# Attention of three layers: the maximum taken off in SBUF by GpSimd, differences transposed, exp into transposed probabilities

### Which function is being tuned?

```python
# layer 0 (no projections): q from layernorm(x), k and v from ctx, causal taken off by -999999 * mask
weights = softmax(q @ k.T / sqrt(16) - NEG_BIAS * mask)          # per batch and head
out = where(queries_mask, weights @ v, 0)
# layer 1: q = x @ Wq.T, k, v = ctx @ Wk.T, ctx @ Wv.T + bv
mask = triu(ones((256, 256)), k=0); mask[0, 0] = False           # row 0 attends key 0, later rows attend earlier keys
probs = softmax(where(mask, -inf, q @ k.T * scale))
out = (probs @ v) @ Wo.T + bo
# layer 3: q and k of length one, attn_bias of 256 x 256
out = (softmax(l2norm(q) * scale_mul @ l2norm(k).T + attn_bias) @ v) @ Wo + bo
x = x + tanh(g_xattn[layer]) * out
```

### What does the change do?

In layers 0, 1 and 3, VectorE writes rows and maxima as before, into 8 buffers in place of 4. GpSimd then takes the maximum off every row in place (two instructions for a head; the list of heads for ScalarE is empty in all three layers). TensorE transposes the differences, not the probabilities, and one exp of ScalarE reads all blocks from PSUM and writes the transposed probabilities to SBUF; no copy follows. The row sums come from 16 columns of ones beside the values of each head, so the product with the values is 32 rows high for each head and has its own bank half. The result is copied by ScalarE, transposed back (8 blocks for each batch), divided by the row sums by VectorE, and in layers 1 and 3 transposed again (4 blocks) for the output product. Layer 1 leaves out the keys 128 to 255 for the queries 0 to 127: scores, row, difference, one of four transposes, a quarter of exp, a quarter of the value product. GpSimd's ten split operations of a batch now lie between the subtractions, one for each of the steps 1 to 10, and the values of the next batch at steps 12 and 14.

```diff
-RS = 4
+RS = 8
...
-        Ssb = sb("Ssb", [P, RS, TPB, SEQ])
-        Pb = sb("Pb", [P, PS, TPB, SEQ])
+        qgate = sb("qgate", [P, TT])
+        Srow = sb("Srow", [P, RS, TPB, SEQ])
+        Pb = Srow[:, RS - PS:RS, :, :]
         PTb = sb("PTb", [P, TS, TPB, SEQ])
-        nmax = sb("nmax", [P, PS, TPB])
+        nmax = sb("nmax", [P, RS, TPB])
...
+        DIFF_ACT = {0: (), 1: (), 3: ()}
...
+        def keys_of(layer, qt):
+            return P if layer == 1 and qt == 0 else SEQ
...
+        def split_pool(pool, layer, b, n):
...
+            i, w = n // 4, n % 2
+            left = src[w][:, :, bs(b)] if i == 0 else R[:, w]
+            if n == 0:
+                pool.wait_ge(parts_out, b * 32 + nth[layer] * 32 * BATCH)
+                pool.sem_inc(waited_pool, 1)
+            elif n >= 2:
+                pool.wait_ge(split_done, b * 10 + (sb + n - 1))
+                pool.sem_inc(waited_pool, 1)
+            if n % 4 < 2:
+                pool.tensor_copy(S3[:, w, i], left).then_inc(split_done, 1)
+            else:
+                pool.tensor_tensor(R[:, w], left, S3[:, w, i], ALU.subtract).then_inc(split_done, 1)
...
             dve.wait_ge(s.s, b * NH + k + 2)
-            dve.wait_ge(s.p, b * NH + k + 1 - RS + PS)
+            reached(dve, s.t, b, NH, k + 1 - RS)
             dve.sem_inc(waited, 1)
             for qt in range(TPB):
-                ins = dve.tensor_tensor_reduce(Ssb[:, k % RS, qt, :], psum[:, SBANK[k % 2], qt * SEQ:(qt + 1) * SEQ],
-                                               biasL[:, qt, :], -1.0, 3.0e38, ALU.add, ALU.min,
-                                               nmax[:, k % PS, qt:qt + 1])
+                n = keys_of(layer, qt)
+                ins = dve.tensor_tensor_reduce(Srow[:, k % RS, qt, 0:n], psum[:, k % 2, qt * SEQ:qt * SEQ + n],
+                                               biasL[:, qt, 0:n], -1.0, 3.0e38, ALU.add, ALU.min,
+                                               nmax[:, k % RS, qt:qt + 1])
             ins.then_inc(s.sm, 1)
+        def diff_pool(pool, layer, b, k):
+            s = att[layer]
+            b, k = b + k // NH, k % NH
+            pool.wait_ge(s.sm, b * NH + k + 1)
+            pool.sem_inc(waited_pool, 1)
+            for qt in range(TPB):
+                x = Srow[:, k % RS, qt, 0:keys_of(layer, qt)]
+                ins = pool.tensor_scalar(x, x, nmax[:, k % RS, qt:qt + 1], None, ALU.subtract)
+            ins.then_inc(s.dp, 1)
...
+        def trans_pe(pe, layer, b, k):
+            s = att[layer]
+            b, k = b + k // NH, k % NH
+            diffed(pe, layer, b, k)
+            reached(pe, s.p, b, NH, k - 1)
+            at = 0
+            for kt in range(TPB):
+                for qt in range(TPB):
+                    if kt * P >= keys_of(layer, qt):
+                        continue
+                    mm = pe.transpose(psum[:, 2 + k % 2, at:at + P], Srow[:, k % RS, qt, kt * P:(kt + 1) * P],
+                                      ident[:, :])
+                    at += P
+            mm.then_inc(s.t, 1)
+        def expt_act(act, layer, b, k):
+            s = att[layer]
+            b, k = b + k // NH, k % NH
+            act.wait_ge(s.t, b * NH + k + 1)
+            if k % QUAD == 0:
+                reached(act, s.av, b, QUAD, k // QUAD - 1)
+            n = width(layer)
+            act.activation(PTb[:, k % TS, :, :].rearrange("p a t -> p (a t)")[:, 0:n], psum[:, 2 + k % 2, 0:n], ACT.Exp,
+                           scale=1.0 if k in DIFF_ACT[layer] else -1.0).then_inc(s.p, 1)
...
+        def pv_pe(pe, layer, b, r, g):
             s = att[layer]
...
+            pe.wait_ge(s.p, b * NH + QUAD * g + QUAD)
             if g == 0:
...
+                pe.wait_ge(s.v, b * TPB + TPB)
+            if g % 2 == 0:
+                reached(pe, s.oc, b, 2, g // 2 - 1)
             for kt in range(TPB):
                 for j in range(QUAD):
                     k = QUAD * g + j
-                    mm = pe.matmul(psum[32 * j:32 * j + 32, 4, m * SEQ:(m + 1) * SEQ], Vpad[:, kt, HEADS[k], :],
-                                   PTb[:, k % TS, kt, :], start=(n == 0 and kt == 0),
-                                   stop=(n == 1 and kt == TPB - 1))
+                    q0 = P if layer == 1 and kt else 0
+                    p0 = 2 * P if kt else 0
+                    mm = pe.matmul(psum[32 * j:32 * j + 32, 4 + g // 2, g % 2 * SEQ + q0:g % 2 * SEQ + SEQ],
+                                   Vpad[:, r, kt, k, :],
+                                   PTb[:, k % TS, :, :].rearrange("p a t -> p (a t)")[:, p0:p0 + SEQ - q0],
+                                   start=(kt == 0), stop=(kt == TPB - 1), skip_group_check=True)
             mm.then_inc(s.av, 1)
+        def ocopy_act(act, layer, b, half):
+            s = att[layer]
+            act.wait_ge(s.av, b * QUAD + 2 * (half + 1))
+            reached(act, s.ot, b, 1, 0)
+            act.activation(OTs[:, 2 * half:2 * half + 2, :], psum[:, 4 + half, :].rearrange("p (g t) -> p g t", g=2),
+                           ACT.Copy).then_inc(s.oc, 1)
+        def otrans_pe(pe, layer, b):
+            s = att[layer]
+            pe.wait_ge(s.oc, b * 2 + 2)
+            reached(pe, s.fin if layer else s.yn, b, 1, 0)
+            for qt in range(TPB):
+                for g in range(QUAD):
+                    mm = pe.transpose(psum[:, 6 + qt, g * P:(g + 1) * P], OTs[:, g, qt * P:(qt + 1) * P], ident[:, :])
+            mm.then_inc(s.ot, 1)
+        def oview(lo, n):
+            return psum[:, 6:8, :].rearrange("p q (h w) -> p q h w", w=32)[:, :, :, lo:lo + n]
+        def ynorm_dve(dve, layer, b):
+            s = att[layer]
+            dve.wait_ge(s.ot, b + 1)
+            steps_ = 1 if layer else 2
+            dve.reciprocal(rrec[:, :, :].unsqueeze(3), oview(16, 1)).then_inc(s.rr, 1)
+            dve.wait_ge(s.rr, b * steps_ + 1)
+            if not layer:
+                dve.tensor_tensor(rrec[:, :, :], rrec[:, :, :],
+                                  qgate[:, bs(b, TPB)].unsqueeze(2).broadcast_to([P, TPB, NH]), ALU.mult
+                                  ).then_inc(s.rr, 1)
+                dve.wait_ge(s.rr, b * steps_ + 2)
+            for qt in range(TPB):
+                ins = dve.tensor_tensor(xtmp[:, qt, :].rearrange("p (h w) -> p h w", w=16), oview(0, 16)[:, qt],
+                                        rrec[:, qt, :].unsqueeze(2).broadcast_to([P, NH, 16]), ALU.mult)
+            ins.then_inc(s.yn, 1)
+        def ytrans_pe(pe, layer, b):
+            s = att[layer]
+            pe.wait_ge(s.yn, b + 1)
+            for c in range(DC):
+                for qt in range(TPB):
+                    mm = pe.transpose(psum[:, 7, c * SEQ + qt * P:c * SEQ + (qt + 1) * P], xtmp[:, qt, c * P:(c + 1) * P],
+                                      ident[:, :])
+            mm.then_inc(s.yt, 1)
+        def ycopy_act(act, layer, b):
+            s = att[layer]
+            act.wait_ge(s.yt, b + 1)
+            reached(act, s.wo, b, 1, 0)
+            act.activation(YT[:, :, :], psum[:, 7, :].rearrange("p (c t) -> p c t", c=DC), ACT.Copy).then_inc(s.yc, 1)
...
+        OCOPY_AT, OTRANS_AT, YNORM_AT, YTRANS_AT, WO_AT = (12, 4), 5, 6, 8, 10
...
+            if cur if k >= T_LAG else prev:
+                trans_pe(pe, layer, b, k - T_LAG)
+            if k % QUAD == 3 and (cur if k >= T_LAG + QUAD else prev):
+                g = (k - T_LAG - QUAD) // QUAD
+                if g >= 0:
+                    pv_pe(pe, layer, b, r, g)
+                else:
+                    pv_pe(pe, layer, b - 1, 1 - r, QUAD + g)
+            if prev and k == OTRANS_AT:
+                otrans_pe(pe, layer, b - 1)
+            if prev and layer and k == YTRANS_AT:
+                ytrans_pe(pe, layer, b - 1)
+            if prev and layer and k == WO_AT:
                 final_pe(pe, layer, b - 1)
...
         def att_step_act(act, layer, b, pair, r, k, cur, prev):
...
+            if cur if k >= T_LAG else prev:
+                expt_act(act, layer, b, k - T_LAG)
+            if (k - 1) % NH in DIFF_ACT[layer] and (cur if k else prev):
+                diff_act(act, layer, b, k - 1)
+            if prev and k == OCOPY_AT[1]:
+                ocopy_act(act, layer, b - 1, 1)
+            if cur and k == OCOPY_AT[0]:
+                ocopy_act(act, layer, b, 0)
+            if prev and layer and k == YTRANS_AT:
+                ycopy_act(act, layer, b - 1)
...
+        def att_step_pool(pool, layer, b, r, k, cur, prev, later, nxt):
+            if (k - 1) % NH not in DIFF_ACT[layer] and (cur if k else prev):
+                diff_pool(pool, layer, b, k - 1)
+            if later and 1 <= k <= 10:
+                split_pool(pool, layer, b + 2, k - 1)
+            if nxt and k in (12, 14):
+                values_pool(pool, layer, b + 1, 1 - r, (k - 12) // 2)
```

More of the change, by code:

```diff
@@ L213, in __init__ @@
             def __init__(s, n):
[L216 to L222, removed]
+                s.s, s.sm, s.p, s.t, s.av, s.rr = (
```

(217 more changed lines are left out.)

75 lines of the change are left out of this document (24 added, 51 removed).

### Where does the old version spend its time?

One profiled execution on the slowest core, in us unless ns is written; L12 is line 12 of the kernel. 1 busy time (PEld: TensorE's weight loads), 2 busy tenths in 40 slices (PEclk: granted clock), 3 DMA queues, 4 the chain that ended last, 5 costly groups with the idle time before them and its releaser, 6 DMA issues.

```text
span 2879.5 us, 42119 instructions
## 1 busy us (share of the span) xinstructions
PE 2360.3 (82%) x12748; PEld 1730.7 (60%) x12748; DVE 1207.5 (42%) x3600; ACT 1093.2 (38%) x3165; POOL 474.9 (16%) x682
## 2 busy tenths in 40 slices
PE   3757588699999993998898699999996688629993
PEld 2544355555777772666666476678884265518882
DVE  5867688621111114454555521110004588712222
ACT  3966398511111111544454321122222299502220
POOL 2321142040000004000000021000005043041104
PEclk7989799799999996999999889999998899859996
DMA  7661376020444434000000021035552275025553
GB/s 145 112 123 57 56 112 96 31 97 35 153 153 160 169 130 132 1 1 1 1 0 1 20 96 54 5 111 192 191 188 70 41 125 99 0 107 201 182 199 121
DMA packets 134399, 271.45 MB, mean 94 GB/s; under 512 B 14096, under 2 KB 118588, under 8 KB 125696
## 3 DMA queue, kind: packets, MB, share of 16 engines
q1 hardware_dynamic: 115840, 117.65, 19.0%
q0 software_dynamic: 18432, 152.33, 14.2%
HBM read 214.04 MB, written 56.36 MB: 94 GB/s over the span
## 4 chain that ended last, share of the span: by engine, by line
PE 67%; DVE 11%; issue 7%; ACT 7%; DMA 5%; POOL 2%; SPq 1%; DVEq 0%; ACTq 0%; POOLq 0%
PE psum L1629 18%; PE psum L1640 11%; PE psum L1444 7%; PE psum L1458 6%; PE psum L530 4%; ACT Pb L520 4%; PE psum L576 3%; PE psum L945 2%; DVE Ssb L507 2%; PE psum L990 2%; DMA arena<-yrows,Pb 2%; PE psum L1057 2%; PE psum L490 2%; PE psum L1005 2%; DVE PTb L561 2%
## 5 line engine op out<-in xcount | busy, mean ns | idle before, releaser
L1629 PE MATMUL psum<-arena 128*128 128x256 f32 (+1 forms) x2400 | 539.1, 383 | 6.1 <-DMA arena<-in_f3r,Pb 4.2
L1629 PEld LDWEIGHTS psum<-arena 128*128 128x128 f32 (+1 forms) x2400 | 440.0, 187 | 96.5 <-issue 23.2
L520 ACT ACTIVATE Pb<-Ssb,nmax 128x256 f32<-128x256 f32 x768 | 380.8, 498 | 138.0 <-DVE nmax L507 131.4
L1640 PE MATMUL psum<-arena 128*128 128x256 f32 x1504 | 348.2, 384 | 0.0
L507 DVE CUSTOM_DVE_ANT_0 Ssb<-psum,biasL 128x256 f32<-128x256 f32 x768 | 284.9, 418 | 95.1 <-PE psum L490 63.3
L530 PE MATMUL psum<-ident,Pb 128*128 128x128 f32 x2048 | 321.3, 281 | 1.3 <-ACT Pb L520 1.1
L1640 PEld LDWEIGHTS psum<-arena 128*128 128x128 f32 x1504 | 275.4, 190 | 54.5 <-issue 22.3
L1695 DVE TENSOR_TENSOR arena<-arena,psum 128x256 f32<-128x256 f32 x224 | 94.1, 420 | 503.3 <-ACT arena L1673 503.3
L561 DVE COPY PTb<-psum 128x512 f32<-128x512 f32 x368 | 252.0, 685 | 84.5 <-PE psum L530 84.5
L530 PEld LDWEIGHTS psum<-ident,Pb 128*128 128x128 f32 x2048 | 243.8, 144 | 50.1 <-issue 34.1
L490 PE MATMUL psum<-arena 96*128 96x256 bf16 x768 | 154.9, 285 | 127.8 <-DMA arena<-parts 66.4
(11 more groups left out here) (254 smaller groups left out, 2883.9 us busy)
## 6 DMA issues: line engine op xcount, KB each, us to landing
arena<-parts SPq DMA_DIRECT2D x288, 128.0 KB, 5.9
arena<-xrows SPq DMA_DIRECT2D x64, 256.0 KB, 2.8
yrows<-arena SPq DMA_DIRECT2D x64, 256.0 KB, 2.1
parts<-HT SPq DMA_DIRECT2D x32, 384.0 KB, 3.3
parts<-arena SPq DMA_DIRECT2D x16, 384.0 KB, 3.2
xrows<-arena SPq DMA_DIRECT2D x1, 5888.0 KB, 24.7
arena<-in_f2s SPq DMA_DIRECT2D x2, 2180.0 KB, 11.7
arena<-in_w SPq DMA_DIRECT2D x6, 512.0 KB, 3.6
```

Source lines behind the costliest of these rows:

```text
L520: ins = act.activation(Pb[:, k % PS, qt, :], src, ACT.Exp, bias=nmax[:, k % PS, qt:qt + 1], scale=sc, accum_out=acc)
L1629: mm = pe.matmul(psum[0:w, bank + n % 2, 0:GT], wv[:, kc, k * P:k * P + w], XT[:, s, kc, :], start=(kc == 0), stop=(kc == DC - 1))
L1640: mm = pe.matmul(psum[:, 4 + s, t * D:(t + 1) * D], hidT[0:w, k, t * P:(t + 1) * P], d[0:w, k, :], start=(k == 0), stop=(k == nf - 1))
```

### How fast was the old version?

| | before |
|---|---|
| runs | 2876.86, 2880.86, 2886.87 us |
| profiled execution, its own time | 2881.27 us |
| its span in the trace | 2879.5 us |
| mean granted TensorE clock | 0.924 of full speed |
| PE busy, share of the span | 2360.3 us, 82% |
| VectorE busy | 1207.5 us, 42% |
| ScalarE busy | 1093.2 us, 38% |
| GpSimd busy | 474.9 us, 16% |

### What happened to the run time?

Run time went up by 9.9%.

The kernel became slower: 3163.93 us (median of 4 runs, 3160.27 to 3165.12) against 2878.86 us for the kernel before in the same sessions. The ratio is 1.0989 with a 95% interval of 1.0954 to 1.1024. The span of the profiled execution grew from 2879.5 to 3162.9 us, by 283.4 us.

The account below looks back on a forecast made before the run. GpSimd becomes busiest: 22.2 us a batch in layers 0 and 3, 20.6 in layer 1 (23 and 21 with waits). Layer 1 gains 22 less 5, layer 0 about 6, layer 3 loses 0 to 4: about 20, so 2862 us, range 2815 to 2930.

Parts of the forecast that it names:

- the size of the subtraction: GpSimd in layers 0 and 3: 32 subtractions a batch at 0.40 us, priced as the select of that size, 12.7 us.
- GpSimd's sum: GpSimd's batch: subtractions 12.7 us, split 8.3, values about 1.2; 22.2 us in layers 0 and 3, about 20.6 in layer 1.
- The strongest case on the other side: Subtraction takes 0.58 us, GpSimd needs 28 us a batch, kernel ends at about 2950 us; chance of slower overall 0.33.
- The step on the last two batches: The last two batches have no split and run at TensorE's pace, about 20.5 and 17 us.
- ScalarE's half of the argument: ScalarE's work halves: one exp of 128x512 a head, about 0.58 us, so 9.3 us a batch and two copies more.
- TensorE's estimate: TensorE gains some 4 to 8 transposes at 0.16 us: about 19.7 us a batch in layer 3, 16 in layer 1.
- The ten idle microseconds of a pair in layer 0: A layer 0 pair takes 55.0 us, ten over two layer 1 batches, cause unnamed; about 6 us gain, half the possible.

### Why was the prediction wrong?

The main cause of the loss is one operation. The kernel went from 2878.86 to 3163.93 us, and 263 us of that lie in the attention of layers 0, 1 and 3. GpSimd's subtraction of a column from a row of 256 takes 0.93 us, and the change puts 32 of them (in layer 1, 16 of 256 and 16 of 128 columns) into every batch; GpSimd was then busy for all of a batch of 37.8 us in layer 0, 33.2 in layer 1 and 37.5 in layer 3, where a batch had taken 22.6 us in layers 1 and 3 and 27.5 in layer 0. Giving 10 of the 16 heads to ScalarE, with the rest of the change kept, brought the time back to that of the kernel before (2876.19 us, ratio 1.000); giving it 4 brought back 154 of the 285 us (one run).

- **The step that failed** is the size of the subtraction. The prediction took 0.40 us for a half of a head, 256 columns, because a select of the same shape on the same engine takes 0.398. Measured by itself, ahead of the attention, the subtraction takes 0.924 us for 256 columns and 0.604 for 128. Thirty-two of them are 29.7 us for a batch, and not 12.7. With the split and the values, about 9.2 us, the sum is 39, which is what the trace has but for a short overlap of one operation's end with the next one's start (37.8). So the terms of GpSimd's sum were the right ones, and one of them was less than half of what it had to be. An operation of another name is no price for this one, even with the same shape, type and engine.
- The strongest case on the other side had the right mechanism, GpSimd as the limit of a batch, at 2950 us. Its size failed in the same way: it priced the subtraction by half of a 512-wide two-input operation (0.58 us for 256), and the one-input form is slower still. As written its working doesn't come out either: six batches in each of three layers at 6 us each are 108 us, so about 2990. With the subtraction written as a two-input operation the kernel took 2928.46 us; that this is near 2950 is in part luck, as GpSimd was then busy for about 25 us of a batch and not 28.
- The step on the last two batches (no split, so TensorE's pace, about 20.5 and 17 us) fell with the size: even without the split, the 16 heads of a batch were about 29 us on GpSimd in layer 3, and at the end of that layer it did 36 subtractions in a row in 32.9 us.
- ScalarE's half of the argument held: exp of 128x512 takes 0.597 us (0.58 was said), and ScalarE is busy for 9 to 11 us of a batch, not 20.6. That gain couldn't show, as GpSimd set the pace.
- TensorE's estimate (19.7 us for a batch in layer 3, 16 in layer 1) was right in size: with 10 heads on ScalarE it was busy for 19.7 us of a batch in layer 3 and 16.2 in layer 1, at a granted clock of 1.00. In the changed kernel the clock was 0.71 to 0.82 and a batch showed as 25 to 26 us of busy time, but TensorE was the one that waited.
- The ten idle microseconds of a pair in layer 0, of which the prediction counted half as a gain, are gone with 10 heads on ScalarE: three batches in a row took 22.7 us each, across the border of two pairs. In the kernel before they were two pauses of VectorE at that border, 4.7 and 7.1 us, that nothing in the trace releases (the last column is the pause). In the changed kernel GpSimd is busy across these borders and a batch takes 37.8 us on either side. What the pauses are, and why they are gone, was not tested.

```profile
145.34 0.76 DVE L705 TENSOR_TENSOR biasL<-causal,ACC 128x256 f32<-128x256 f32 x2 [4.70 <-issue]
153.19 0.42 DVE L507 CUSTOM_DVE_ANT_0 Ssb<-psum,biasL 128x256 f32<-128x256 f32 x1 [7.09 <-issue]
```

- What is left open: with 10 heads on ScalarE a batch takes 22.7 us in layer 0 and 23.7 in layer 3, though no engine is busy for more than 19.75 of it. The attention of layer 3 was then still 11.6 us longer than in the kernel before, while layers 0 and 1 were 14.3 and 9.8 us shorter. Which wait sets that pace was not tested, so that the change would have won 20 us with a subtraction of 0.40 us is not shown.

The Trainium skill, page GPSIMD Engine Reference, section 3.1 (Elementwise), has short loop bodies of GpSimd run at 1.03 cycles an element; an estimate by that page, at its 1.2 GHz, is 0.22 us for 256 elements before any cost of starting. The trace doesn't agree: from 128 to 256 columns the subtraction grew by 0.32 us, 2.5 ns a column, and the measurement decides. The same page's section 1 names the access to SBUF that GpSimd shares with VectorE as a place of contention for some forms of VectorE's instructions. The subtraction's price did not come that way here: it took 0.924 us ahead of the attention, also while VectorE had no work, and 0.929 us in it.

### What carries over to other kernels?

Before work goes to another engine for every item of a loop, price the very operation there, in its form and shape, by a run of a few of them; a neighbour in the instruction list was wrong by a factor of 2.3 here. An engine that looks idle (16% of the span) has room only where the stretch has room: count its work for one batch, with what it already does there, against the time of that batch. And when an operation on GpSimd is too slow, try the same arithmetic in another form first: the repeated second input cost 0.61 us where the column operand cost 0.92.

### What did the runs show of the hardware?

- On GpSimd, subtracting a column from 128x256 in f32 takes 0.924 us, a constant 0.850 us, and the same column as a repeated second input 0.614 us. The form with fewer operands is the slower one.
- A repeated second input was also quicker than a full one: 1.050 us for 128x512 against 1.161 us for the split's differences of that size.
- TensorE's granted clock, a mix of 1.2 and 2.4 GHz, was 0.71 to 0.82 of full speed in the batches where it waited for GpSimd, and 1.00 in the kernel with 10 heads on ScalarE, whose batches took 22.7 us in layer 0. The same 170 or so products of a batch of layer 0 were 25.28 us of busy time at 0.77 and 17.80 us at 1.00. By the clock alone 17.80 us would become 23.1 (an estimate); the other 2 us were not explained.
